# Gate products of three chunks as three f32r products each, with both parts made by VectorE

## The edit

The gate products of chunk 0 stay as they are. For chunks 1 to 3, VectorE rounds the convolved columns to f32r and subtracts the rounded from the full columns, and does the same once with the two gate weights; each product then becomes three. VectorE's order changes with it: the column rest of expert 0 goes ahead of the weight rest of expert 1, and the taps of chunk 3 go behind the eviction of expert 0.

```diff
+        xc_hi = sb("xc_hi", [P, TC], F32R)
+        xc_lo = sb("xc_lo", [P, TC], F32R)
+        wg_hi = sb("wg_hi", [P, 2 * D], F32R)
+        wg_lo = sb("wg_lo", [P, 2 * D], F32R)
...
-        DVE_LATE = {1: "clip1 gated2", 2: "gated3", 3: "recur0 recur1", 4: "recur2 recur3", 5: "rows0 rows1",
+        DVE_LATE = {0: "taps3 split2", 1: "split3 clip1 gated2", 2: "gated3", 3: "recur0 recur1", 4: "recur2 recur3", 5: "rows0 rows1",
...
-                w = WR_T if i < 2 else WI_T
-                mm(gate[n % 2][:, :], par[:, w:w + D], xc[:, c * TC + (i % 2) * HT:c * TC + (i % 2 + 1) * HT],
-                   start=True, stop=True).then_inc(gate_mm, 1)
+                if c == 0:
+                    w = WR_T if i < 2 else WI_T
+                    mm(gate[n % 2][:, :], par[:, w:w + D], xc[:, (i % 2) * HT:(i % 2 + 1) * HT],
+                       start=True, stop=True).then_inc(gate_mm, 1)
+                    return
+                if c == 1:
+                    pe.wait_ge(wg_lo_done, 1)
+                pe.wait_ge(xc_lo_done, 2 * (c - 1) + i % 2 + 1)
+                w = slice(0, D) if i < 2 else slice(D, 2 * D)
+                half = slice((i % 2) * HT, (i % 2 + 1) * HT)
+                mm(gate[n % 2][:, :], wg_hi[:, w], xc_hi[:, half], start=True, stop=False)
+                mm(gate[n % 2][:, :], wg_hi[:, w], xc_lo[:, half], start=False, stop=False)
+                mm(gate[n % 2][:, :], wg_lo[:, w], xc_hi[:, half], start=False, stop=True).then_inc(gate_mm, 1)
...
+            def split_gates():
+                v.tensor_copy(wg_hi[:, :], par[:, WR_T:WR_T + 2 * D]).then_inc(wg_hi_done, 1)
+                dve.wait_ge(wg_hi_done, 1)
+                v.tensor_tensor(wg_lo[:, :], par[:, WR_T:WR_T + 2 * D], wg_hi[:, :].bitcast(F32),
+                                ALU.subtract).then_inc(wg_lo_done, 1)
+
+            def split(c):
+                convolved(dve, 2 * c + 1)
+                if c >= 2:
+                    dve.wait_ge(gate_mm, 4 * c)
+                halves_of = [slice(i * HT, (i + 1) * HT) for i in range(2)]
+                for i, half in enumerate(halves_of):
+                    v.tensor_copy(xc_hi[:, half], xc[:, c * TC + i * HT:c * TC + (i + 1) * HT]).then_inc(xc_hi_done, 1)
+                for i, half in enumerate(halves_of):
+                    dve.wait_ge(xc_hi_done, 2 * (c - 1) + i + 1)
+                    v.tensor_tensor(xc_lo[:, half], xc[:, c * TC + i * HT:c * TC + (i + 1) * HT],
+                                    xc_hi[:, half].bitcast(F32), ALU.subtract).then_inc(xc_lo_done, 1)
...
             dve.wait_ge(xnT_done, 4)
             taps_of_chunk(1)
+            columns_rest(0)
             weights_rest(1)
-            columns_rest(0)
+            split_gates()
+            split(1)
             dve.wait_ge(xnT_done, NH)
             taps_of_chunk(2)
-            taps_of_chunk(3)
```

More of the change, by code:

```diff
@@ L207, in rglru_moe_kernel @@
         conv_dve = sem("conv_dve")
+        wg_hi_done = sem("wg_hi_done")
+        wg_lo_done = sem("wg_lo_done")
+        xc_hi_done = sem("xc_hi_done")
+        xc_lo_done = sem("xc_lo_done")
         gate_mm = sem("gate_mm")
@@ L1001, in taps_of_chunk @@
                 convolve(2 * c, 2 * c + 2)
-            names = {"gated": gated, "clip": clip, "recur": recur, "rows": rows}
+            def split_gates():
[14 more added lines that the diff above has]
+                                    xc_hi[:, half].bitcast(F32), ALU.subtract).then_inc(xc_lo_done, 1)
+            names = {"gated": gated, "clip": clip, "recur": recur, "rows": rows, "taps": taps_of_chunk, "split": split}
             dve.wait_ge(xnT_done, 4)
             taps_of_chunk(1)
+            columns_rest(0)
             weights_rest(1)
-            columns_rest(0)
+            split_gates()
+            split(1)
             dve.wait_ge(xnT_done, NH)
             taps_of_chunk(2)
-            taps_of_chunk(3)
             for e in range(E):
```

## The program it belongs to

```python
xn = layernorm(x)                                  # 16 x 256 x 128
x_conv = causal_depthwise_conv(xn, conv_w, conv_b) # 4 taps
r_t = sigmoid(x_conv @ W_r.T + b_r)                # the gate products
i_t = sigmoid(x_conv @ W_i.T + b_i)
a_t = sigmoid(log_a) ** (8.0 * r_t)
b_t = sqrt(clip(1 - a_t * a_t, 0)) * i_t * x_conv
h = scan(a_t * h + b_t) over time
attn = rmsnorm(h @ W_out.T) * gamma
e, p = argmax and maximum of softmax(xn @ Wr)      # 8 experts, at most 512 tokens each
y = p * (relu(xn @ W1[e]) @ W2[e])                 # 128 -> 512 -> 128
out = x + attn + y
```

## Baseline

| | |
|---|---|
| time, median of 3 runs | 143.5 us (143.38 to 145.03) |
| time of the profiled execution | 142.27 us |
| span of the profile | 140.5 us |
| TensorE matmul busy | 106.7 us, 76% |
| VectorE busy | 96.4 us, 69% |
| ScalarE busy | 92.9 us, 66% |
| GpSimd busy | 88.7 us, 63% |
| chain that ended last | TensorE 34%, VectorE 25%, ScalarE 19%, DMA 9%, issue 6% |
| gate products (line 504) | 8% of the chain |

### One profiled run, no edit

One profiled execution on the slowest core, in us unless ns is written; L12 is line 12 of the kernel. 1 busy time (PEld: TensorE's weight loads), 2 busy tenths in 40 slices (PEclk: granted clock), 3 DMA queues, 4 the chain that ended last, 5 costly groups with the idle time before them and its releaser, 6 DMA issues.

```text
span 140.5 us, 2123 instructions
## 1 busy us (share of the span) xinstructions
PE 106.7 (76%) x681; PEld 86.3 (61%) x681; DVE 96.4 (69%) x224; ACT 92.9 (66%) x210; POOL 88.7 (63%) x104
## 2 busy tenths in 40 slices
PE   5689876899989999999999559689999999000000
PEld 5688774764458759659659449679899798000000
DVE  7447789949999981454423089999991969933870
ACT  2268963579568579679679979359499496603730
POOL 8926648057887875887787787898787684710000
PEclk9999999999999999999999999999999999755555
DMA  3995963781435162411611611111111110129996
GB/s 92 313 252 127 366 254 152 252 358 65 124 126 177 47 205 64 181 42 49 191 58 55 188 56 42 37 34 37 37 60 43 39 56 21 53 73 288 327 345 182
DMA packets 14346, 19.20 MB, mean 137 GB/s; under 512 B 1673, under 2 KB 10121, under 8 KB 14336
## 3 DMA queue, kind: packets, MB, share of 16 engines
q1 hardware_dynamic: 8464, 12.91, 28.8%
q0 software_dynamic: 2048, 4.13, 9.5%
q10 hardware_dynamic: 3824, 2.04, 5.3%
HBM read 10.76 MB, written 8.39 MB: 136 GB/s over the span
## 4 chain that ended last, share of the span: by engine, by line
PE 34%; DVE 25%; ACT 19%; DMA 9%; issue 6%; POOL 1%; POOLq 1%; SPq 1%; DVEq 1%; ACTq 0%
PE bank L504 8%; PE bank L561 8%; PE bank L548 5%; ACT sq L715 5%; PE bank L550 5%; PE bank L549 5%; DMA x_tok<-in_x 4%; DMA dec<-y_rows 3%; DVE xc L937 3%; DVE xnT L972 3%; ACT w_hi L655 2%; DVE stats L785 2%; DVE xg_lo L944 2%; DVE inp L968 2%; ACT xn_tok L616 2%
## 5 line engine op out<-in xcount | busy, mean ns | idle before, releaser
L372 POOL DMA_INDIRECT xn_tok<-xn_rows,idx_in x32 | 38.4, 1199 | 14.9 <-issue 14.9
L379 POOL DMA_INDIRECT y_rows<-xn_tok,idx_out x32 | 33.8, 1056 | 12.3 <-issue 10.4
L561 PE MATMUL bank<-w_raw,h_sb 128*128 128x128 f32 x256 | 29.9, 275 | 0.0
L561 PEld LDWEIGHTS bank<-w_raw,h_sb 128*128 128x128 f32 x256 | 29.2, 192 | 0.0
L702 ACT ACTIVATE h_sb<-bank 128x512 f32<-128x512 f32 x32 | 19.2, 599 | 11.1 <-PE bank L550 9.0
L548 PE MATMUL bank<-xg_hi,w_hi 128*128 128x512 f32 x32 | 14.3, 446 | 5.7 <-DVE xg_lo L944 5.7
L504 PE MATMUL bank<-xc,par 128*128 128x512 f32 x32 | 15.4, 599 | 0.0
L944 DVE TENSOR_TENSOR xg_lo<-bank,xg_hi 128x512 fp32r<-128x512 f32 x8 | 5.5, 687 | 11.7 <-ACT xg_hi L696 11.7
L348 POOL TENSOR_SCALAR xn_tok<-x_tok,rstd,nmr 128x128 f32<-128x128 f32 x16 | 8.7, 557 | 7.0 <-DVE nmr L795 7.0
L550 PE MATMUL bank<-xg_hi,w_lo 128*128 128x512 f32 x32 | 12.5, 392 | 0.0
L549 PE MATMUL bank<-xg_lo,w_hi 128*128 128x512 f32 x32 | 12.5, 391 | 0.0
(11 more groups left out here) (119 smaller groups left out, 210.0 us busy)
## 6 DMA issues: line engine op xcount, KB each, us to landing
w_raw<-in_weights SPq DMA_DIRECT2D x8, 512.0 KB, 3.7
y_rows<-sca SPq DMA_DIRECT2D x4, 512.0 KB, 6.2
dec<-y_rows SPq DMA_DIRECT2D x8, 256.0 KB, 4.8
xn_rows<-xn_tok SPq DMA_DIRECT2D x3, 512.0 KB, 3.6
x_tok<-in_x SPq DMA_DIRECT2D x2, 512.0 KB, 7.4
out<-dec SPq DMA_DIRECT2D x4, 256.0 KB, 3.5
out<-dec ACTq DMA_DIRECT2D x4, 256.0 KB, 3.7
x_tok<-in_x ACTq DMA_DIRECT2D x1, 512.0 KB, 9.1
```

The costliest lines, as they stand in the source:

```text
L372: g.indirect_dma_start(gathered[:, s * D:(s + 1) * D], None, xn_rows, bass.IndirectOffsetOnAxis(ap=idx_in[:, s:s + 1], axis=0)).then_inc(g ...
L379: g.indirect_dma_start(y_rows, bass.IndirectOffsetOnAxis(ap=idx_out[:, s:s + 1], axis=0), gathered[:, s * D:(s + 1) * D], None, bounds_che ...
L561: last = mm(tile_of(e, s), h_sb[:, k * CAP + s * P:k * CAP + (s + 1) * P], w_raw[:, e, F + k * D:F + (k + 1) * D], start=(k == 0), stop=(k ...
```

## Measured

The edit saved 1.9% of the run time.

The changed kernel takes 140.65 us, the median of 10 runs (139.77 to 142.1), against 143.42 us of the kernel before on the same chip (10 runs, 142.08 to 145.03). The ratio is 0.9813 with a 95% interval of 0.9776 to 0.9851: 2.7 us less, with 2.1 to 3.2 us inside the interval. The profiled execution took 140.81 us, its span is 139.0 us; that of the kernel before took 142.27 us with a span of 140.5 us, so these two differ by only 1.5 us. Each ratio compares runs of the fast state alone and so is not the quotient of the two medians, which are over all runs; a gain in microseconds is taken from the ratio.

The account below looks back on a forecast made before the run. The chain of waits was taken to run through TensorE until about 75 us; 1.5 us from gate products plus up to 0.6 from the column rest gave 2.1, of which 1.9 arrive: 141.6 us, range 140.4 to 143.4.

Parts of the forecast that it names:

- the gate products themselves: TensorE, chunks 1 to 3: gates of a chunk take 3.1 to 3.2 us instead of 3.68, saving 1.5 us for three.
- two banks, each emptied by ScalarE's tanh: TensorE's gate products: four triples need 2.76 us, but waits for ScalarE to empty the two banks make it 3.1 to 3.2.
- The column rest that goes first: VectorE, first experts: column rest ahead of a 0.60 us weight rest in the chain, gaining up to 0.6 us.
- VectorE pays: VectorE: at 0.6 us an operation, a split costs at most 2.4 us, the weights' about 0.6; 8 us new work.
- split 2: VectorE: ends with the taps near 57.5 us, just when TensorE comes to chunk 2 (57.2).
- the way to the slower side: VectorE's 8 us of new work delays split 2 by a microsecond or two; with stretched GpSimd issues, 144.0 us.
- Its other half: GpSimd: VectorE's new work stretches a few issues from 1.0 to 1.5 us, helping use up the gain.
- GpSimd's queue as the next limit: The end: first scatter up to 0.75 us earlier, last-expert wait 1.9; about 2.3 us can go before GpSimd sets the end.
- the share that arrives: Whole kernel: 1.9 of the 2.1 us saved is expected to arrive in the measured time.

## Afterwards

### Why the prediction was right

It gave 141.6 us (140.4 to 143.4), no more than 2% faster as the likeliest case; 140.65 lies inside, and the ratio 0.9813 is just under 2% faster (the interval, 0.9776 to 0.9851, goes over that line).

- **The main cause is the gate products themselves, about 1.6 us.** The prediction sized a chunk's gates at 3.1 to 3.2 us in place of 3.68; the trace has 3.14, which for three chunks is 1.6 us. With the change, but with VectorE's first two subtractions in their old order, the kernel took 140.91 us, by its ratio of 0.9889 (0.9836 to 0.9943) 1.6 us less than the kernel before, and its trace wins 1.6 us over the three chunks, 1.5 of it still there at the last expert's first scatter. With everything of the change but the short products it took 142.52 us and gained nothing that can be measured (ratio 0.9983, 0.9942 to 1.0025).
- **Why three short products, of 0.69 us against 0.86, gave 0.54 us a chunk and not more.** The prediction said that two banks, each emptied by ScalarE's tanh, set the pace. With a third bank the gates took 2.76 us, four triples without a stop, so the 0.37 us was the wait for a bank.
- **The column rest that goes first: up to 0.6 us.** The prediction gave up to 0.6 us for putting the subtraction that the first up product needs ahead of one for a later expert. That exchange made alone in the kernel before gave 142.35 us against 142.77, a ratio of 0.9959, 0.6 us (0 to 1.2); the time alone does not quite exclude no gain, and its trace keeps 0.5 us up to the last expert's first scatter. TensorE then starts the first up product right behind its own gate product, where it had waited 0.60 us; VectorE is out of the chain there.
- **VectorE pays, but on time.** The prediction took 0.6 us for each operation and had split 2 (the rounded part and the rest of chunk 2's columns) end at 57.5, just when TensorE would come (57.2). The subtractions took 0.64 us, the casts only 0.38 to 0.41, a split 2.0 us in place of 2.4, and it ended at 56.9, before TensorE came at 57.14. There was more room than the prediction saw, because the first product asks only for the first half of the split, which is done 0.64 us earlier. The Trainium skill, page "VectorE: DVE Perf Modes", section "Mode 2×_2P — use both read ports for one tensor", says that an fp32 operation with one source in SBUF can use both read ports and run at twice the rate, and one with two tensor sources cannot. The two durations agree in direction: the cast is 1.6 to 1.7 times as fast, not twice.
- **It is on time only because the taps of chunk 3 moved.** With the taps put back and the rest of the change kept, TensorE waited 2.13 us for VectorE and the kernel took 144.1 us, slower than before (ratio 1.0116, 1.0059 to 1.0173). This is the way to the slower side that the prediction named, a delay by VectorE, though at another product: the up product of expert 1, not split 2. Its other half, issues of GpSimd stretched by VectorE's new work, did not come: GpSimd was busy 88.1 us in place of 88.7.
- **GpSimd's queue as the next limit.** The prediction allowed 2.3 us before GpSimd itself sets the end. The room was larger: the first scatter started 1.34 us earlier, not 0.75, because the gathers ahead of it ended 0.60 us earlier too. With 2.11 us used, GpSimd's last wait was 1.33 us, and 1.03 of it was slack, since some 0.30 us stands between any two issues. With three gate banks, which took another 1.04 us, that slack was gone.
- **The term that was mis-sized** is the share that arrives, put at 1.9 of 2.1 us. Up to the last expert's first scatter none was lost: it came 2.11 us earlier, and the two parts made alone keep 1.5 and 0.5 us up to there in their traces. The times say 2.7 us (2.1 to 3.2), and 2.6 (1.3 to 3.8) in a repetition; the two profiled executions differ by only 1.5 us, as the stretch behind that scatter took 22.2 us in the one and 22.8 in the other, most of it a read of the experts' rows of 4.72 against 5.34 us. In the eight profiled executions, which all do the same work there, it took 21.9 to 22.9 us. Where the half microsecond between 2.1 and the medians comes from stays open: no trace shows it, and it is no larger than this spread. Of the 0.95 us between 141.6 and 140.65, 0.2 us is the share that the prediction took off, and most of the rest is this half microsecond.

### What to carry to other kernels

Where TensorE is the chain, an f32 product replaced by three f32r products (0.23 us each for 512 columns here, against 0.86) saves a fifth of it, if the engine that makes the rounded part and the rest has room before the product is due; look for the room in its timeline, and make it by moving work that is not due yet. A shorter product is then paced by the banks it writes to: the wait until another engine has emptied a bank was worth 0.37 us a chunk here, as much as two thirds of what the change itself brought per chunk. And a subtraction that the next product waits for belongs ahead of one that nobody waits for yet.

### What the runs showed of the hardware

TensorE's clock at a wait. Each of the eight profiled executions has the same wait of 3.08 us for VectorE, which begins between about 76 and 81 us. Behind it the granted clock stayed full (1.00) in those of the kernel before and of the changed kernel, and fell to half (1.2 of 2.4 GHz) in the other six, among them another run of the same changed kernel; in the kernel with the taps of chunk 3 early it also fell behind a wait of 2.13 us (0.56 and 0.59 in the four microseconds behind it). TensorE's stretches (from and to, length, busy time and count, granted clock, DMA share, GB/s), first of the changed kernel, then of its repetition, then of the kernel with f32 products and unused splits:

```profile
80.00:82.00 2.00, 1.97 (x9) 1.00 0.11 33
82.00:84.00 2.00, 2.00 (x15) 1.00 0.14 41
```

```profile
80.00:82.00 2.00, 1.89 (x5) 0.65 0.12 33
82.00:84.00 2.00, 2.00 (x6) 0.50 0.17 41
```

```profile
80.00:82.00 2.00, 0.40 (x1) 0.70 0.13 33
82.00:84.00 2.00, 2.00 (x6) 0.50 0.21 61
```

The cost depends on who is the chain there. In the repetition the up product took 1.6 us longer (80.11 to 84.55 against 80.03 to 82.91) and nothing was lost, since VectorE's recurrence carries the chain in that stretch and the last expert's scatter started at 116.25 against 116.20. With the f32 products and unused splits it took 5.5 us (81.60 to 87.08), a microsecond longer still, TensorE became the chain, and the 0.6 us won before was gone: the last expert's scatter started at 118.57, against 118.31 in the kernel before. The Trainium skill, page "TensorE: Matmul & The Clock Gate", section "What's actually happening", says that the clock has only these two levels, and that the moment at which it rises at a kernel's start differs from run to run of the same kernel. The two levels are what the rows show; here it is the fall behind a wait that differs, between two runs of the changed kernel.
